# Edge counts in bf16 products beside the fp32 slot product, in a two-network graph kernel

**Trace summary.** One profiled execution on the slowest core, in us unless ns is written; L12 is line 12 of the kernel. 1 busy time (PEld: TensorE's weight loads), 2 busy tenths in 40 slices (PEclk: granted clock), 3 DMA queues, 4 the chain that ended last, 5 costly groups with the idle time before them and its releaser, 6 DMA issues.

```text
span 621.9 us, 6718 instructions
## 1 busy us (share of the span) xinstructions
PE 527.2 (85%) x2038; PEld 253.0 (41%) x2038; DVE 306.0 (49%) x766; ACT 210.2 (34%) x465; POOL 253.2 (41%) x208
## 2 busy tenths in 40 slices
PE   3467898887541999999998887969999999999996
PEld 1103232222200565666654333438744444444442
DVE  8992854003700788888888669073035001330033
ACT  1214111100003887878718677253201110001200
POOL 9677777777665898989930000000000000000000
PEclk9677989999665999999999999979999999999999
DMA  8995999999795233230040305882000000000001
GB/s 299 410 414 213 389 368 392 414 402 410 266 388 192 83 122 103 102 114 24 1 153 0 136 2 117 219 187 87 0 1 0 0 0 2 0 0 1 0 17 51
DMA packets 25586, 94.50 MB, mean 152 GB/s; under 512 B 4176, under 2 KB 6608, under 8 KB 18768
## 3 DMA queue, kind: packets, MB, share of 16 engines
q1 hardware_dynamic: 20592, 86.97, 38.5%
q10 hardware_dynamic: 864, 5.34, 2.2%
q0 software_dynamic: 4096, 1.78, 1.1%
HBM read 84.41 MB, written 9.67 MB: 151 GB/s over the span
## 4 chain that ended last, share of the span: by engine, by line
PE 60%; POOL 22%; issue 9%; ACT 4%; DVE 4%; DMA 1%; DVEq 0%; POOLq 0%; ACTq 0%
PE ps L948 28%; POOL edge_rows L446 20%; PE ps L1062 17%; PE ps L1153 5%; PE ps L1110 2%; PE ps L970 2%; PE ps L1073 2%; PE ps L1098 2%; DVE neg_max L844 1%; ACT pool_mem L586 1%; PE ps L943 1%; PE ps L1077 1%; ACT pool_mem L592 1%; DMA pool_mem<-edge_rows 1%; DVE stats L775 1%
## 5 line engine op out<-in xcount | busy, mean ns | idle before, releaser
L446 POOL DMA_INDIRECT edge_rows<-pool_mem x128 | 124.4, 972 | 48.1 <-issue 48.1
L830 DVE TENSOR_TENSOR dense<-ps,dense 128x160 f32 x384 | 103.3, 320 | 48.2 <-PE ps L1062 46.3
L1062 PE MATMUL ps<-qk,pool_mem 128*128 128x320 f32 x384 | 108.7, 441 | 19.7 <-ACT pool_mem L557 19.7
L300 POOL TENSOR_TENSOR qk<-pool_mem 128x1280 f32<-128x1280 f32 x48 | 110.8, 2338 | 14.3 <-PE ps L1062 9.1
L970 PE MATMUL ps<-ring,wrows 128*32 128x512 f32 x576 | 89.9, 680 | 21.1 <-DMA ring<-whole 18.5
L1062 PEld LDWEIGHTS ps<-qk,pool_mem 128*128 128x128 f32 x384 | 73.0, 193 | 60.4 <-issue 25.8
L948 PE MATMUL ps<-dense,qk 128*128 128x512 f32 x192 | 83.1, 592 | 0.0
L548 ACT ACTIVATE none<-iota_f,pool_mem 128x128 f32<-128x128 f32 x192 | 61.2, 390 | 3.8 <-DMA pool_mem<-edge_rows 2.3
L948 PEld LDWEIGHTS ps<-dense,qk 128*128 128x128 f32 x192 | 36.2, 190 | 44.0 <-issue 44.0
L948 PE MATMUL ps<-dense 128*128 128x512 f32 x96 | 47.2, 637 | 4.6 <-ACT dense L483 4.6
L970 PEld LDWEIGHTS ps<-ring,wrows 128*32 128x32 f32 x576 | 18.1, 116 | 75.6 <-issue 39.8
(11 more groups left out here) (148 smaller groups left out, 519.8 us busy)
## 6 DMA issues: line engine op xcount, KB each, us to landing
ring<-whole SPq DMA_DIRECT2D x48, 1024.0 KB, 8.7
ring<-left SPq DMA_DIRECT2D x16, 768.0 KB, 8.2
w_rows<-wrows SPq DMA_DIRECT2D x16, 256.0 KB, 7.5
dense<-w_rows SPq DMA_DIRECT2D x16, 256.0 KB
edge_rows<-dense ACTq DMA_DIRECT2D x2, 1296.0 KB, 14.6
pool_mem<-edge_rows ACTq DMA_DIRECT2D x1, 2160.0 KB, 9.0
edge_rows<-pool_mem POOLq DMA_INDIRECT x128
dense<-w SPq DMA_DIRECT2D x4, 512.0 KB, 5.3
```

Source lines behind the costliest of these rows:

```text
L300: eng.tensor_tensor(batch_of(rhs, b, RHS_TURNS).rearrange("p s (a r) -> p s a r", r=BIN), edges[:, own, 1:1 + NM].unsqueeze(3).to_broadcas ...
L446: pool.indirect_dma_start(out=edge_rows, out_offset=bass.IndirectOffsetOnAxis(ap=edge_idx[:, j:j + 1], axis=0), in_=fields[:, j, :], in_of ...
L830: dve.tensor_tensor(to, got[:, own], to, ALU.add).then_inc(added, 1)
L1062: mm(ps[:, slot_bank(s), 0:SLOT_W], targets[:, s % (TURNS * BATCH), :], rhs[:, s % (RHS_TURNS * BATCH), :], start=True, stop=True).then_in ...
```

**Old kernel.**

- median of three runs: 624.63 us (624.14 to 624.95)
- profiled execution, its own time: 623.68 us
- its span in the profile: 621.9 us
- mean granted TensorE clock: 0.938 of full speed
- busy: TensorE / VectorE / ScalarE / GpSimd: 527.2 / 306.0 / 210.2 / 253.2 us
- slot loop, first product to last addition: about 200 to 324 us of the span

**Reference program.**

```python
# attention: e^bias of each edge and head, summed by (row, col)
scores = jnp.einsum('ehd,ehd->eh', q[row], k[col]) * scale + bias
m = jax.ops.segment_max(scores, row, num_segments=L)
p = jnp.exp(scores - m[row])
ssum = jax.ops.segment_sum(p, row, num_segments=L)
alpha = p / ssum[row]
out = jax.ops.segment_sum(alpha[:, :, None] * v[col], row, num_segments=L)
...
# relational layer: messages by edge type, summed over edges
w = jnp.einsum('rb,bio->rio', att, basis)
gate = jax.nn.sigmoid(x_j @ gate_w[r, :, 0])
msgs.append(gate[:, None] * x_j @ w[r])
msg = jnp.where((edge_type == 0)[:, None], msgs[0], msgs[1])
agg = jax.ops.segment_sum(msg, row, num_segments=x.shape[0])
return agg + x @ root + bias
```

**Patch.** The ninth field stays the mark of the first edge type; the tenth (the second type) is gone from the edge records and from `rhs`. The fp32 product of a slot covers the eight weights alone (256 columns). The count of the first type comes from a second product, in bf16, of the upper half words of `targets` and of `rhs`, 32 columns; the count of all edges comes from a third, in bf16, of the same upper half words and the one-hot of the column as it stands in the edge records. All three write the same PSUM bank, and VectorE adds 320 columns as before. The test for pairs without an edge reads the count of all edges alone, and GpSimd subtracts the first type's counts from it once both are transposed, which gives those of the second type.

```diff
--- before.py
+++ after.py
@@ -40,8 +40,9 @@
 NS = 192
 FIRST_SLOTS = 32
 NM = H + TYPES
-FIELDS = 1 + NM + BIN // 2
-SLOT_W = NM * BIN
+NF = H + 1
+FIELDS = 1 + NF + BIN // 2
+SLOT_W, PRODUCT_W, WEIGHT_W = NM * BIN, NF * BIN, H * BIN
 BATCH = 4
 BATCHES = NS // BATCH
 TURNS, RHS_TURNS = 4, 3
@@ -185,14 +186,19 @@
         def column_of(records):
 
             words = records.rearrange("p e f -> p (e f)").bitcast(BF16).rearrange("p (e f) -> p e f", f=2 * FIELDS)
-            return words[:, :, 2 * (1 + NM):2 * FIELDS]
+            return words[:, :, 2 * (1 + NF):2 * FIELDS]
 
         edges, at = carve(pool_mem, 0, [NS, FIELDS])
         targets, at = carve(pool_mem, at, [TURNS * BATCH, P])
         assert at <= POOL_WORDS
         in_bin = column_of(edges)
 
-        rhs, at = carve(qk, H * N, [RHS_TURNS * BATCH, SLOT_W])
+        def upper_halves(tile):
+
+            halves = tile.rearrange("p s n -> p (s n)").bitcast(BF16).rearrange("p (s n two) -> p s n two", s=tile.shape[1], two=2)
+            return halves[:, :, :, 1]
+
+        rhs, at = carve(qk, H * N, [RHS_TURNS * BATCH, PRODUCT_W])
         assert at <= 2 * H * N
         apart = none[:, :, :].rearrange("p c n -> p (c n)").bitcast(F32).rearrange("p (k n) -> p k n", n=P)
 
@@ -253,7 +259,8 @@
         qk_mm, qk_ev, v_mm, v_ev = sem("qk_mm"), sem("qk_ev"), sem("v_mm"), sem("v_ev")
         apart_ready, target_ready, rhs_ready = sem("apart_ready"), sem("target_ready"), sem("rhs_ready")
         slot_mm, low_added, slot_added = sem("slot_mm"), sem("low_added"), sem("slot_added")
-        mask_ready, none_ready, counts_mm, counts_ev = (sem(n) for n in ("mask_ready", "none_ready", "counts_mm", "counts_ev"))
+        mask_ready, none_ready, counts_mm, counts_ev, other_ready = (
+            sem(n) for n in ("mask_ready", "none_ready", "counts_mm", "counts_ev", "other_ready"))
         score_mm, max_ready, exp_done = sem("score_mm"), sem("max_ready"), sem("exp_done")
         weighed, inverted = sem("weighed"), sem("inverted")
         normed = [sem(f"normed{e}") for e in range(2)]
@@ -299,8 +306,8 @@
             own = slice(b * BATCH, (b + 1) * BATCH)
             eng.tensor_tensor(
                 batch_of(rhs, b, RHS_TURNS).rearrange("p s (a r) -> p s a r", r=BIN),
-                edges[:, own, 1:1 + NM].unsqueeze(3).to_broadcast([P, BATCH, NM, BIN]),
-                in_bin[:, own, :].unsqueeze(2).to_broadcast([P, BATCH, NM, BIN]), ALU.mult).then_inc(rhs_ready, 1)
+                edges[:, own, 1:1 + NF].unsqueeze(3).to_broadcast([P, BATCH, NF, BIN]),
+                in_bin[:, own, :].unsqueeze(2).to_broadcast([P, BATCH, NF, BIN]), ALU.mult).then_inc(rhs_ready, 1)
 
         block = ctx.enter_context(nc.Block())
 
@@ -421,10 +428,8 @@
                         att_sb[:, layer, :, t:t + 1].to_broadcast([P, VARIANTS, SET_ROWS]), ALU.mult).then_inc(att_ready, 1)
 
             pool.wait_ge(typ_in, 16)
-            first, second = (fields[:, :, 1 + H + t:2 + H + t].rearrange("p e f -> p (e f)") for t in range(TYPES))
-            pool.tensor_scalar(first, typ_i, 0.0, None, ALU.is_equal).then_inc(fields_ready, 1)
-            pool.wait_ge(fields_ready, 1)
-            pool.tensor_scalar(second, first, -1.0, 1.0, ALU.mult, ALU.add).then_inc(fields_ready, 1)
+            pool.tensor_scalar(fields[:, :, 1 + H:2 + H].rearrange("p e f -> p (e f)"), typ_i, 0.0, None, ALU.is_equal)\
+                .then_inc(fields_ready, 1)
             pool.iota(iota_f[:, :], [[1, P]], base=0, channel_multiplier=0,
                       allow_small_or_imprecise_dtypes=True).then_inc(iota_ready, 1)
             pool.iota(slot_id, [[P, 2]], base=0, channel_multiplier=1,
@@ -432,7 +437,7 @@
 
 
             pool.wait_ge(fill_done, 32)
-            pool.wait_ge(fields_ready, 2)
+            pool.wait_ge(fields_ready, 1)
             pool.wait_ge(row_ready, 1)
             pool.wait_ge(weight_ready, H)
             for j in range(EC):
@@ -456,6 +461,12 @@
 
                     pool.wait_ge(slot_mm, BATCH * (b - RHS_TURNS + 1))
                 slot_rhs(pool, b)
+
+
+            pool.wait_ge(counts_ev, TYPES * NC)
+            for c in range(NC):
+                pool.tensor_tensor(counts_t[1][:, c, :], counts_t[1][:, c, :], counts_t[0][:, c, :], ALU.subtract)\
+                    .then_inc(other_ready, 1)
 
         @block.scalar
         def _(act):
@@ -834,8 +845,7 @@
 
             def no_edges(r):
 
-                dve.scalar_tensor_tensor(none[:, r, :], mats[:, r, H, :], -1.0, mats[:, r, H + 1, :],
-                                         ALU.mult, ALU.is_equal).then_inc(none_ready, 1)
+                dve.tensor_scalar(none[:, r, :], mats[:, r, H + 1, :], 0.0, None, ALU.is_equal).then_inc(none_ready, 1)
 
             def largest(j):
 
@@ -1049,6 +1059,7 @@
             pe.wait_ge(off_ready, 1)
             pe.wait_ge(qk_ev, 2 * NC)
 
+            targets_16, rhs_16 = upper_halves(targets), upper_halves(rhs)
             for s in range(NS):
                 if s % BATCH == 0:
                     if n < 2 * TILES and slots_batch_of_tile(n) == s // BATCH:
@@ -1059,8 +1070,11 @@
                     pe.wait_ge(rhs_ready, s // BATCH + 1)
                 if s >= len(SLOT_BANKS):
                     pe.wait_ge(slot_added, s - len(SLOT_BANKS) + 1)
-                mm(ps[:, slot_bank(s), 0:SLOT_W], targets[:, s % (TURNS * BATCH), :], rhs[:, s % (RHS_TURNS * BATCH), :],
-                   start=True, stop=True).then_inc(slot_mm, 1)
+                bank, to, of = slot_bank(s), s % (TURNS * BATCH), s % (RHS_TURNS * BATCH)
+                mm(ps[:, bank, 0:WEIGHT_W], targets[:, to, :], rhs[:, of, 0:WEIGHT_W], start=True, stop=True)
+
+                mm(ps[:, bank, WEIGHT_W:PRODUCT_W], targets_16[:, to], rhs_16[:, of, WEIGHT_W:PRODUCT_W], start=True, stop=True)
+                mm(ps[:, bank, PRODUCT_W:SLOT_W], targets_16[:, to], in_bin[:, s, :], start=True, stop=True).then_inc(slot_mm, 1)
 
             pe.wait_ge(slot_added, NS)
             def scores(j):
@@ -1180,6 +1194,7 @@
                         pe.wait_ge(msg_ev, TYPES * NC * layer + g - 3)
                     product(n, [(in_t[:, c, n * P:(n + 1) * P], w[:, c, t, :]) for c in range(NC)], msg_mm)
                 pe.wait_ge(msg_ev, TYPES * NC * (layer + 1))
+                pe.wait_ge(other_ready, NC)
                 return lambda n: product(4 + n, [(counts_t[t][:, c, n * P:(n + 1) * P], msgs[:, t, c, :]) for t in range(TYPES)
                                              for c in range(NC)], agg_mm, start=False)
 
```

**Outcome.** The edit cost 1.3% of the run time.

| | before | after |
|---|---|---|
| median, measured together | 624.38 us (623.93 to 624.95) | 632.40 us (631.68 to 633.97) |
| ratio to before, 95% interval | 1 | 1.0133 (1.0110 to 1.0156) |
| span of the profiled execution | 621.9 us | 630.0 us |
| mean granted TensorE clock | 0.938 | 0.931 |

What follows compares the result with a forecast made beforehand. It took TensorE to bound the slot loop: 0.035 us more a slot times 192 is 6.7 us, about 1 us comes back, so +5.7 us. Forecast 630.3 us, range 616 to 640.

Steps and rivals of the forecast that it cites:

- TensorE bounds the loop; GpSimd's and VectorE's work there is off the path: Slot loop: TensorE sets the pace at 0.551 us a slot; GpSimd's shorter multiply and VectorE's unchanged adds do not matter.
- Two bf16 products cost 0.055 us: Slot loop, TensorE: the two added 32-column bf16 products, each with its weight load, cost 0.05 to 0.06 us a slot.
- The next fp32 load is left open by about 0.09 us: Slot loop, TensorE: the next slot's fp32 load, near 0.12 us, hides only under a 32-column product, leaving perhaps 0.09 us.
- The price of a slot: Slot loop, TensorE: 0.551 - 0.110 + 0.055 + 0.09 = 0.586 us a slot, 0.035 us more, 6.7 us over 192.
- About 1 us comes back, since VectorE no longer trails at the end: End of the slot loop: VectorE no longer runs on behind TensorE, which returns about 1 us.
- The subtractions on the idle GpSimd add nothing: After the slot loop: four subtractions on the then idle GpSimd, wanted only in the second network, add no visible time.
- What would have made it faster, a short load or one that starts ahead (616 us): Slot loop: fp32 load short or starting ahead, 0.50 us a slot, VectorE limiting the gain, about 616 us; faster 0.3.

**Why the direction was right and the size too small.**

The kernel got 8.0 us slower, 624.4 to 632.4 us. **The main cause: TensorE bounds the slot loop, and each of the 192 slots now ends with two short products, behind which the next fp32 load of weights stands open (TensorE waits for it, since the product ahead is too short to hide it).** The loop grew from 123.9 to 128.4 us, 4.5 of the 8.1 us between the two profiled spans. In steady state a slot went from 0.538 to 0.569 us: 0.107 us less for 64 fp32 columns fewer, 0.054 us more for two bf16 products, 0.083 us more for the open load, +0.030. The first fp32 pass (an fp32 product runs as two) shows it, 462 ns where the second takes 379. With the same products in an order that puts a short one ahead of every other fp32 product only, a slot took 0.525 us, the loop 122.2 us and the kernel 627.4 us; with the old fp32 product cut into 256 and 64 columns, without any bf16, a slot took 0.655 us and the kernel 645.2 us. The second cause, 2.1 us, is four subtractions on GpSimd that slow VectorE down in the attention.

The forecast was 630.3 us, 5.7 more than before. That it came this near is in part luck: it put 5.7 us on the slot loop, which gave 4.5, and nothing on the attention, which gave 2.1. The other 1.5 us between the two spans lie ahead of the loop (1.1) and in the last stretch (0.4).

Point by point:

- **TensorE bounds the loop; GpSimd's and VectorE's work there is off the path: right.** GpSimd needed 0.58 us a slot before, which looks longer than TensorE's 0.551, but with the basis tiles between the slots TensorE took 9.81 us for 16 slots, 0.61 each. GpSimd's multiply shrank from 2.34 to 2.13 us a batch and GpSimd only idled longer, 15.2 us of 80 instead of 6.3.
- **Two bf16 products cost 0.055 us: right, 0.054.** Taking every second half word as weights costs nothing that can be seen: the products start 0.025 to 0.03 us apart, as sixteen fp16 products of 64 columns with unbroken weights did in the kernel before. The Trainium skill, "TensorE: Matmul & The Clock Gate", section on Fast Weight Load, has the fast load for 128 columns of weights that are not fp32, packed or strided; the trace agrees that such loads are fast, with 0.027 us for load and product, where an fp32 load alone takes 0.108.
- **The next fp32 load is left open by about 0.09 us: right, 0.083.** It was estimated at 0.12 us from the difference of the records (190 and 98 ns); by the records the two fp32 loads of a slot start 0.108 us apart when nothing covers them. The Trainium skill, "TensorE: Matmul & The Clock Gate", section on LDWEIGHTS, gives the time of a load in ns as its columns / 1.2, by which an estimate for 128 columns is 107 ns; the trace of these fp32 loads agrees, with 108 ns.
- **The price of a slot: somewhat too high, 0.586 us against 0.569.** It began from 8.81 us over 16 slots, 0.551, which holds 0.2 us of the passage from each basis tile to the slots; steady slots took 0.538 us. Half of these 0.2 us is a load that was open before as well: the first pass behind a tile took 0.54 us where others took 0.43, and after the change 0.48 where a pass that waits for nothing took 0.38. So one slot in 16 pays nothing new for its load. The loop grew by 4.5 us, not by 5.7.
- **About 1 us comes back, since VectorE no longer trails at the end: too much, about 0.3.** From the end of the last basis tile to the first scores it was 8.20 us before and 8.18 after. TensorE's twelve slots there grew by 12 x 0.031 less 0.1, an estimate of 0.27 us from the slot times, so that is what came back; VectorE's last additions still ran on for 1.2 us behind the last product.
- **The subtractions on the idle GpSimd add nothing: wrong.** This is the step that failed. They run early in the attention, and while they ran both engines slowed down: three operations of VectorE took 1.05, 1.48 and 1.75 us instead of 0.67, 0.48 and 0.68, and came onto the chain of waits, where ScalarE's had been before; GpSimd's took up to 1.71 us instead of 1.27. That cost 2.1 us of the span. With the subtractions moved to the feed-forward, VectorE's operations were back at 0.68 and 0.48 us, the attention was as long as before, 93.6 us instead of 95.7, and the kernel took 629.2 us. That GpSimd was idle before was read as free room; what had to be read was whether VectorE had work then that the rest would soon wait for. The Trainium skill, "SBUF — State Buffer", section on the two sides of SBUF, has GpSimd and VectorE share a pair of ports that one of them holds for a whole instruction, where VectorE's operation is in a two-port mode, or has two inputs in SBUF while GpSimd reads SBUF. The trace fits that: the operation of two inputs grew from 0.68 us to 1.75 and that of one input from 0.48 to 1.48, each by less than one subtraction of GpSimd (1.27 us). That the ports are the reason, no run here separates.
- **What would have made it faster, a short load or one that starts ahead (616 us): did not happen.** The fp32 load starts 0.03 us behind that of the bf16 product ahead of it (250.03 and 250.06 us in the timeline) and no sooner. Where only every other fp32 product stood behind a short one, a slot took 0.525 us instead of 0.569: about half of the 0.083 us went away, and TensorE gained by the order of the products, not by an earlier load.

What stays open: the first slot product came 1.1 us later in the profiled execution. Across six traces of this kernel's forms it lies between 199.7 and 201.3 us, and one with the same changed code ahead of the loop had 200.1, so it is not laid to the change. Why the granted clock at the start of the feed-forward differs from one execution to another (0.61 to 0.86) isn't known; it made the last stretch 0.4 us longer after the change.

**What to carry to other kernels.**

Cutting columns from an fp32 product saves by the column, but the load of the next fp32 pass's weights is hidden only as far as the product ahead of it is long: here the load took 0.108 us, so a bf16 product of 32 or 64 columns ahead of an fp32 one gave back 0.08 us each time. If narrow products are wanted, put several together, or merge them: with the short products of two slots put together the slot loop took 6.2 us less and the kernel 5.0 us less; with both counts in one product of 64 columns, and without the subtractions, the kernel took 624.2 us, as long as before the change. Before moving elementwise work to an idle GpSimd, look whether VectorE has work at that moment that others wait for; four operations of 1.3 us cost 2.1 us there, and slowed nothing of VectorE's 100 us later, where it was idle.

**What the runs showed of the hardware.**

- A strided bf16 load of 128 x 128 weights, every second half word of fp32 data, with a product of 32 columns took 0.027 us, four times quicker than the 0.108 us of an fp32 load of the same size.
- An fp32 product of 64 columns, two passes, adds 0.17 us to the chain when issued by itself, and the product behind it takes 0.06 us longer (0.49 instead of 0.43); as part of a product of 320 the same columns cost 0.107 us.
- VectorE's one-input operation, 0.48 us alone, was slowed as much as its two-input one by GpSimd's fp32 subtraction beside it, by 1.0 and 1.1 us.
- A stretch grew with a lower granted clock by 0.4 to 0.8 us at a time: with TensorE busy throughout, the first 5 us of the feed-forward had 0.86, 0.78 and 0.61 of full speed in three kernels, and the rest of the program lasted 204.2, 204.6 and 205.4 us.
